# Node work around the last layer of a graph network, as two programs over groups of five blocks

**Trace summary.** One profiled execution on the slowest core, in us unless ns is written; L12 is line 12 of the kernel. 1 busy time (PEld: TensorE's weight loads), 2 busy tenths in 40 slices (PEclk: granted clock), 3 DMA queues, 4 the chain that ended last, 5 costly groups with the idle time before them and its releaser, 6 DMA issues. The chain is left out here.

```text
span 5503.9 us, 75383 instructions
## 1 busy us (share of the span) xinstructions
PE 3333.6 (61%) x19022; PEld 2702.4 (49%) x19022; DVE 3268.6 (59%) x10933; ACT 1894.8 (34%) x4964; POOL 3490.1 (63%) x3528
## 2 busy tenths in 40 slices
PE   5877447777567775566636666466654667634433
PEld 4777435555345554445525555355543555523332
DVE  8766547777566766455555545354475888743435
ACT  1222157877334443344424444344441222100000
POOL 0677757775277772777637775677727777047773
PEclk9888667777777776555555555555565665655555
DMA  5333254444244442333323332333323443112222
GB/s 234 109 108 104 74 125 123 123 119 93 74 119 121 125 115 50 77 76 77 63 60 77 77 80 48 90 77 82 75 39 123 131 128 126 16 42 53 53 53 37
DMA packets 296577, 492.10 MB, mean 89 GB/s; under 512 B 118053, under 2 KB 202226, under 8 KB 290915
## 3 DMA queue, kind: packets, MB, share of 16 engines
q0 software_dynamic: 125952, 291.63, 22.0%
q1 hardware_dynamic: 170211, 195.66, 11.3%
HBM read 398.27 MB, written 88.83 MB: 89 GB/s over the span
## 5 line engine op out<-in xcount | busy, mean ns | idle before, releaser
L1018 PE MATMUL bank<-ring,O 128*128 128x264 f32 (+2 forms) x4400 | 1343.7, 462 | 467.7 <-DVE acc L919 445.7
L919 DVE TENSOR_TENSOR acc<-acc,bank 128x264 f32 (+2 forms) x2200 | 758.4, 345 | 1118.2 <-PE bank L1018 878.1
L1018 PEld LDWEIGHTS bank<-ring,O 128*128 128x128 f32 x4400 | 986.3, 282 | 739.4 <-DVE acc L919 586.7
L1064 ACT ACTIVATE Otmp<-iota_f,meta 128x128 bf16<-128x128 f32 x2200 | 694.3, 386 | 0.0
L863 POOL DMA_INDIRECT ring<-table_l0b,meta x440 | 464.9, 1057 | 261.0 <-POOLq L1687 127.2
L1369 POOL DMA_INDIRECT ring<-table_l,meta x440 | 415.5, 944 | 322.8 <-ACTq L1358 189.0
L863 POOL DMA_INDIRECT ring<-table_l0a,meta x440 | 468.7, 1065 | 194.0 <-issue 123.7
L863 POOL DMA_INDIRECT ring<-table_l1a,meta x440 | 435.8, 991 | 227.2 <-issue 121.6
L1184 POOL DMA_INDIRECT ring<-table_l,meta x440 | 422.7, 961 | 243.7 <-issue 131.7
L863 POOL DMA_INDIRECT ring<-table_l0c,meta x440 | 429.4, 976 | 232.0 <-issue 117.6
L258 POOL DMA_INDIRECT sorted_edges<-rec,dest x416 | 405.8, 976 | 262.9 <-DVE dest L333 136.6
(11 more groups left out here) (345 smaller groups left out, 6778.1 us busy)
## 6 DMA issues: line engine op xcount, KB each, us to landing
ODT<-dst_onehots SPq DMA_DIRECT2D x105, 640.0 KB
sorted_edges<-padt SPq DMA_DIRECT2D x20, 1452.0 KB, 30.4
ring<-sorted_edges SPq DMA_DIRECT2D x21, 1320.0 KB, 6.2
evr<-in_edge_attr SPq DMA_DIRECT2D x51, 512.0 KB
ring<-table_l,meta POOLq DMA_INDIRECT x880
dst_onehots<-ODT SPq DMA_DIRECT2D x21, 640.0 KB, 3.7
ring<-table_l0a,meta POOLq DMA_INDIRECT x440
ring<-table_l0b,meta POOLq DMA_INDIRECT x440
```

Of the source, the lines that this page charges most:

```text
L919: v.tensor_tensor(a, a, psS[t % 3][:, 0:WS], ALU.add).then_inc(ac_done.h, 1)
L1018: pe.matmul(psS[t % 3][:, 0:WS], O[gq % 3][:, i % 4, :], ring[:, slot(c, i), 0:WS], start=True, stop=True).then_inc(sg_done.h, 1)
L1064: ins = a.activation(tmp[:, i, :], iota_f[:, :], ACT.Abs, scale=-1.0, bias=e_ld[:, t + i:t + i + 1])
```

**Starting point.**

| | us |
|---|---|
| median of 3 runs (5504.04 to 5511.67) | 5506.12 |
| the profiled execution | 5505.73 |
| its span in the trace | 5503.9 |
| PE / VectorE / ScalarE / GpSimd busy in the span | 3333.6 / 3268.6 / 1894.8 / 3490.1 |
| 4787.0 to 4810.0 (first `node_matmul`, 25 blocks): PE / VectorE / ScalarE busy | 15.44 / 16.23 / 8.15 |
| 5470.0 to 5495.0 (last relu, residual, layer norm): PE / VectorE / ScalarE busy | 0.00 / 23.08 / 0.23 |
| output store: issue begins | 5495.14 |

**Reference program.**

```python
def _L2_gnn_ref(x, ...):
    ...
    msg = a * (t @ Wv + bv)
    aggr = jax.ops.segment_sum(msg, dst, num_segments=N_NODES)
    return residual + jax.nn.gelu(aggr, approximate=False)

def _L3_gnn_ref(node_features, edge_index, W1, b1, W2, b2):
    src = edge_index[:, 0]
    tgt = edge_index[:, 1]
    messages = jax.nn.relu(node_features[src] @ W1.T + b1)
    agg = jax.ops.segment_sum(messages, tgt, num_segments=node_features.shape[0])
    return jax.nn.relu((agg + node_features) @ W2.T + b2)
...
x = _layernorm(x + _L2_gnn_ref(x, ...), axis=-1)
x = _layernorm(x + _L3_gnn_ref(x, edge_index_t, L3_gnn_W1, L3_gnn_b1, L3_gnn_W2, L3_gnn_b2), axis=-1)
return x
```

**Patch.** The node work between edge attention and the last layer becomes one program, `message_table`, and the work behind the last layer another, `result`. Both go through the 25 blocks in five groups of five, with the engines released group by group by semaphores. `GroupProjection` turns and multiplies five blocks at once, with a bias, where there is one, added on TensorE by a product with a row of ones; relu moves from VectorE to ScalarE, the clearing of `acc` too. The table and the output are stored in five parts. The six small loads of weights and biases are issued in edge attention, ahead of its own loads. `node_matmul`, `layernorm_into` and the separate passes go. `centred` (not changed) does the mean, the centring, the square and the variance of five blocks in six VectorE instructions.

```diff
-        def add_norm(src):
-            vector_part(lambda v: link(v, v.tensor_tensor(X[:, :, :], X[:, :, :], src, ALU.add)))
-            layernorm_into(X[:, :, :], X[:, :, :], Z[:, :, 0:D])
...
+        class GroupProjection:
+            def __init__(self, src, W, bias, first, xT5, steps):
+                self.src, self.W, self.bias, self.first, self.xT5 = src, W, bias, first, xT5
+                self.turned, self.kept, self.made, self.stored = steps
+                for x in steps:
+                    x.stage(NG5)
+            def place(self, base, i):
+                return bank[base + i // 4][:, i % 4 * P:(i % 4 + 1) * P]
+            def product(self, i):
+                return self.place(self.first + 2, i)
+            def products(self):
+                return (bank[self.first + 2][:, :].rearrange("p (k e) -> p k e", e=P), bank[self.first + 3][:, 0:P])
+            def turn(self, pe, g):
+                if g:
+                    pe.wait_ge(self.kept.h, self.kept.at(g - 1))
+                for i in range(GB5):
+                    ins = pe.transpose(self.place(self.first, i), self.src[:, g * GB5 + i, :], ident[:, :])
+                ins.then_inc(self.turned.h, 1)
+            def keep(self, a, g):
+                a.wait_ge(self.turned.h, self.turned.at(g))
+                if g:
+                    a.wait_ge(self.made.h, self.made.at(g - 1))
+                a.activation(self.xT5[:, 0:4, :], bank[self.first][:, :].rearrange("p (k e) -> p k e", e=P), ACT.Copy)
+                a.activation(self.xT5[:, 4, :], bank[self.first + 1][:, 0:P], ACT.Copy).then_inc(self.kept.h, 1)
+            def multiply(self, pe, g):
+                pe.wait_ge(self.kept.h, self.kept.at(g))
+                if g:
+                    pe.wait_ge(self.stored.h, self.stored.at(g - 1))
+                for i in range(GB5):
+                    ins = pe.matmul(self.product(i), self.xT5[:, i, :], self.W, start=True, stop=self.bias is None)
+                    if self.bias is not None:
+                        ins = pe.matmul(self.product(i), ones[0:1, 0:P], self.bias, start=False, stop=True)
+                ins.then_inc(self.made.h, 1)
+            def relu(self, a, g, to):
+                a.wait_ge(self.made.h, self.made.at(g))
+                four, one = self.products()
+                a.activation(to[:, g * GB5:g * GB5 + 4, 0:D], four, ACT.Relu)
+                a.activation(to[:, g * GB5 + 4, 0:D], one, ACT.Relu).then_inc(self.stored.h, 1)
...
+        def root_of(a, g):
+            x = small[:, 2, part5(g)]
+            a.wait_ge(s_var.h, s_var.at(g))
+            a.activation(x, x, ACT.Sqrt).then_inc(s_root.h, 1)
+        def variance_of(v, g):
+            x, var = centred(v, g)
+            v.tensor_scalar(var, var, EPS_LN, None, ALU.add).then_inc(s_var.h, 1)
+        def scaled_rows(v, g):
+            x, root = X[:, part5(g), :], small[:, 2, part5(g)]
+            v.wait_ge(s_root.h, s_root.at(g))
+            link(v, v.reciprocal(root, root))
+            v.tensor_tensor(x, x, bc(root, 2, D), ALU.mult).then_inc(s_norm.h, 1)
+        def message_table():
+            for x in (rows_ready, s_var, s_root, s_gelu, s_norm):
+                x.stage(NG5)
+            for x in (s_raw, s_tw):
+                x.stage(1)
+            table = nc.dram_tensor("table_l3", [NB * P, D], f32).ap()
+            values = GroupProjection(Yl, WA[:, 0, 0:D], None, 0, xT5[0], first_steps)
+            messages = GroupProjection(X, turnedW, brow[0:1, 2, 0:D], 4, xT5[1], second_steps)
+            share = own_z[:, :, 0:1]
             with nc.Block() as block:
                 @block.sync
                 def _(sp):
-                    load(sp, out[0:(NB - 1) * P, :].rearrange("(b p) c -> p b c", p=P), src[:, 0:NB - 1, :])
-                    load(sp, out[(NB - 1) * P:N, :], src[0:LASTN, NB - 1, :])
+                    for g in range(NG5):
+                        sp.wait_ge(messages.stored.h, messages.stored.at(g))
+                        sp.dma_start(table[g * GB5 * P:(g + 1) * GB5 * P, :].rearrange("(b p) c -> p b c", p=P),
+                                     Z[:, part5(g), 0:D]).then_inc(s_table, 16)
+                    table_count[0] += 16 * NG5
+                    sp.wait_ge(s_table, table_count[0])
+                @block.vector
+                def _(v):
+                    r = denominators(v, acc[:, :, D:D + 1], 1)
+                    link(v, v.tensor_tensor(share, acc[:, :, D:D + 1], r, ALU.mult))
+                    def average(g):
+                        v.tensor_tensor(Yl[:, part5(g), :], acc[:, part5(g), 0:D], bc(r[:, part5(g), 0], 2, D), ALU.mult).then_inc(
+                            rows_ready.h, 1)
+                    def with_bias(g):
+                        v.wait_ge(values.made.h, values.made.at(g))
+                        for i in range(GB5):
+                            b = g * GB5 + i
+                            ins = v.scalar_tensor_tensor(Z[:, b, 0:D], brow[:, 0, 0:D], share[:, b, :], values.product(i), ALU.mult, ALU.add)
+                        ins.then_inc(values.stored.h, 1)
+                    def normed(g):
+                        v.wait_ge(s_gelu.h, s_gelu.at(g))
+                        link(v, v.scalar_tensor_tensor(X[:, part5(g), :], X[:, part5(g), :], 2.0, Yr[:, part5(g), :], ALU.mult, ALU.add))
+                        variance_of(v, g)
+                    average(0)
+                    average(1)
+                    v.wait_ge(s_prep, prep_count[0])
+                    for s in range(NG5 + 2):
+                        if s < NG5:
+                            with_bias(s)
+                        if s >= 2:
+                            scaled_rows(v, s - 2)
+                        if 1 <= s <= NG5:
+                            normed(s - 1)
+                        if s + 2 < NG5:
+                            average(s + 2)
+                @block.tensor
+                def _(pe):
+                    pe.wait_ge(s_prep, prep_count[0])
+                    pe.transpose(bank[4][:, 0:P], WA[:, 1, 0:D], ident[:, :])
+                    pe.transpose(bank[4][:, P:2 * P], wrow[:, 0:D], ident[:, :]).then_inc(s_raw.h, 1)
+                    def value_rows(g):
+                        pe.wait_ge(rows_ready.h, rows_ready.at(g))
+                        values.turn(pe, g)
+                        values.multiply(pe, g)
+                    value_rows(0)
+                    pe.wait_ge(s_tw.h, s_tw.at(0))
+                    for s in range(NG5 + 2):
+                        if s + 1 < NG5:
+                            value_rows(s + 1)
+                        if s >= 2:
+                            pe.wait_ge(s_norm.h, s_norm.at(s - 2))
+                            messages.turn(pe, s - 2)
+                            messages.multiply(pe, s - 2)
+                @block.scalar
+                def _(a):
+                    def gelu(g):
+                        a.wait_ge(values.stored.h, values.stored.at(g))
+                        a.activation(Yr[:, part5(g), :], Z[:, part5(g), 0:D], ACT.Gelu).then_inc(s_gelu.h, 1)
+                    a.wait_ge(s_raw.h, s_raw.at(0))
+                    a.activation(turnedW, bank[4][:, 0:P], ACT.Copy)
+                    a.activation(WA[:, 1, D:2 * D], bank[4][:, P:2 * P], ACT.Copy).then_inc(s_tw.h, 1)
+                    values.keep(a, 0)
+                    for s in range(NG5 + 2):
+                        if s < NG5:
+                            gelu(s)
+                        if s + 1 < NG5:
+                            values.keep(a, s + 1)
+                        if 1 <= s <= NG5:
+                            root_of(a, s - 1)
+                        if s >= 2:
+                            messages.keep(a, s - 2)
+                            messages.relu(a, s - 2, Z)
+                        if s < NG5:
+                            a.activation(acc[:, part5(s), 0:D], ones[:, 0:1].unsqueeze(1).to_broadcast([P, GB5, D]), ACT.Copy, scale=0.0)
+            return table
+        def result():
+            for x in (rows_ready, s_var, s_root, s_norm):
+                x.stage(NG5)
+            sums = GroupProjection(Yl, WA[:, 1, D:2 * D], brow[0:1, 3, 0:D], 0, xT5[0], first_steps)
+            with nc.Block() as block:
+                @block.sync
+                def _(sp):
+                    for g in range(NG5):
+                        sp.wait_ge(s_norm.h, s_norm.at(g))
+                        b0, b1 = g * GB5, min((g + 1) * GB5, NB - 1)
+                        load(sp, out[b0 * P:b1 * P, :].rearrange("(b p) c -> p b c", p=P), X[:, b0:b1, :])
+                    load(sp, out[(NB - 1) * P:N, :], X[0:LASTN, NB - 1, :])
                     loaded(sp)
+                @block.vector
+                def _(v):
+                    def total(g):
+                        v.tensor_tensor(Yl[:, part5(g), :], acc[:, part5(g), 0:D], X[:, part5(g), :], ALU.add).then_inc(rows_ready.h, 1)
+                    def normed(g):
```

(86 more changed lines are left out.)

**After the run.** The edit hardly moved the run time (-0.32%).

The kernel after takes 5489.58 us (median of 7 runs, 5485.23 to 5493.49) against 5506.25 us for the kernel before (7 runs, 5504.04 to 5511.67). The ratio is 0.9968, with a 95% interval of 0.9957 to 0.998: faster by 0.3%, 17 us, where 44 were forecast. Its profiled execution took 5488.35 us with a span of 5486.5.

The account below looks back on a forecast made before the run. Nearly every microsecond saved in the two node stages comes off the end; ScalarE and its waits pace the middle, VectorE the tail. From 5506 us, 30 less in the middle and 14 in the tail gave 5462 us, range 5446 to 5480.

Parts of the forecast that it names:

- A group's ten matmuls with bias rows take about 4 us: Middle stage: ScalarE waits about 4 us a group for ten matmuls with bias rows, at 0.341 us a record, two a product.
- The middle is paced by ScalarE and its waits, 71 us: Last edge-attention matmul to last layer's first gather: ScalarE about 11 us a group, VectorE about 8; 71 us, 30 less.
- The tail is paced by VectorE, 6.6 us a group, 48 us: Behind the last layer: five VectorE groups 33 us, fill 10, start 1, last store 4.5; about 48 us, 14 less.
- The edge loop keeps its length and starts earlier: Between the two node stages: paced by 440 gathers at 1.25 us each, it keeps its length and only starts earlier.
- The last table store: End of the middle stage: the store is a fifth as large and takes about 4 us instead of 7.9.
- the early loads are hidden: Six loads ahead of edge attention's own cost up to 2 us of queue time, probably hidden behind its first gathers.
- Everything chained, 5536 us: Both node stages: engine waits chain steps without overlap, 22 us a group in middle, 14 in tail; chance of slower 0.02.

**Why the prediction was wrong.**

The measured time, 5489.6 us, lies outside the predicted 5446 to 5480. The direction was right; the gain was 17 us where 44 were forecast.

The main cause is the order of TensorE's products in the new programs. Each block's product with the weights (128 rows) is followed by a product of a single row of ones with the bias. At each change of the row count the next weight load begins only as the matmul before it ends, after 0.22 us without any load, and the start of one product then follows the last by 0.72 us in place of 0.43, both at a granted clock of 0.50. A group of five blocks takes 7.24 us on TensorE. With the same products in grouped order, written beside the result, a group took 4.87 us and the kernel 5468.3 us; alternating, in the same session, 5494.8 us: 26.5 us for the order alone. That is nearly the whole of the 27.3 us that the gain fell short of the forecast. With the bias added by a 128-row product with the identity, the same sum and as many products, the kernel took 5455.4 us, as fast within the intervals as with no bias at all (5452.7 us).

Point by point:

- **A group's ten matmuls with bias rows take about 4 us.** This is the step that failed: they took 7.24. The sum named a mean record of 0.341 us, two a product, which over ten products is 6.8 us, and put 4 in its place without saying why. The records do overlap: ten products of 128 rows each took 4.42 us at a granted clock of 0.50 and 2.33 at 1.00, so for equal rows 4 would have been near. But the record came from a stretch of 128-row products alone, at a granted clock of 0.75 to 0.80, and the new chain alternates 128 rows with one, at 0.50. Most of the miss is the alternation (7.24 against 4.42 at the same clock).
- **The middle is paced by ScalarE and its waits, 71 us.** The mechanism held for the groups that still have a gelu to do, and the size was off: the middle took 86.0 us, and ScalarE's relus waited 37.0 us for the bias products. Five groups at 7.24 in place of 4 us are 16 us, and it took 15 more than forecast. In the last two groups relu followed relu every 9.5 and 9.4 us, which is TensorE's pace, as in the tail. With the one-row products grouped (4.87 us a group) the middle took 72.0 us, so no other large term was missed; with 128-row biases and a higher clock it took 63.3. The table loads are a small part: with a copy in place of gelu the middle lost 6.1 us and the whole kernel no time that can be measured.
- **The tail is paced by VectorE, 6.6 us a group, 48 us.** It was paced by TensorE. Its program runs the transposes of a group (1.3 us) behind the products of the one before and then waits for ScalarE's copy (0.85), so with 7.24 us of products a group takes 9.42 us against VectorE's 6.5. The prediction had no sum for TensorE here; with its 4 us for the products that chain would be 6.2 us and VectorE would indeed set the pace, so this step fell with the one above. TensorE's lines make up 89.5% of the chain of waits from 5427 to 5475 us. Nearly all that going by groups of five blocks saved there, in passes, barriers and stores, was given back, and the tail fell only from 62.1 to 61.0 us. With the one-row products grouped it took 49.4 us. That is near the 48 forecast by luck, as TensorE still paced it at 7.05 us a group. Without the bias VectorE works on without a pause once started, 5.8 to 6.5 us a group, and the tail took 42.7 us, so the forecast's 48 was some 5 too long for a tail that VectorE paces; with 128-row biases it took 44.9.
- **The edge loop keeps its length and starts earlier.** Right: 562.9 us before, 563.1 after. The last table store was right too, 3.5 us from issue to the first gather in place of 7.9 (4 forecast). That the early loads are hidden is not shown: edge attention ended 1.5 us earlier in this profile, but between 4776 and 4791 us in profiles of kernels that are alike up to there, and no run put the loads back.
- **Everything chained, 5536 us.** This adverse case did not happen. VectorE, ScalarE and TensorE overlapped across groups in both programs: in the tail a group took 9.42 us, not 14.

The Trainium skill, "TensorE: Matmul & The Clock Gate", section "Step-by-step: what each phase is for", says that TensorE pulls a weight load ahead of matmuls in flight when the row groups don't conflict or the load goes to the background weights, and that the row count does not matter for its duration. The traces agree on the duration: the ten loads of five one-row products took 2.20 us and those of five 128-row products 2.21. They show loads pulled ahead between products of equal rows: one product's first load begins some 0.4 us before the modelled end of the matmul before it. That was lost where the row count changed, with less than 0.1 us in place of 0.4; which part of the engine holds the load back, no run here shows.

The order's share in the tail owes nothing to the clock: grouped and alternating, both kernels were granted 0.50 throughout it and differ there by 11.9 us. What stays open is the share of the clock in the rest. The kernels with no bias and with 128-row biases were granted more than 0.50 in the tail (0.67 and 0.71), those with one-row products 0.50. Between the 128-row biases and the grouped one-row ones lie 8.7 us in the middle and 4.6 in the tail; part of that is the faster clock, part the two changes of row count a group that are left, and no run separates them. Nor does a run show why the clock stayed down with one-row products.

**What to carry to other kernels.**

Adding a bias on TensorE with a single row of ones between full products is not a free rider: it doubled the number of products and also took away the overlap of weight loads at every change of row count, 7.24 us a group in place of 2.3. Add the bias by the identity over all 128 rows (5455.4 us in place of 5489.6), or keep products of equal row count together. The second was run only with the one-row products written beside the result; grouped products that do add the bias were not run. When work is moved to another engine, redo the sum of that engine's chain from records of the same pattern and at the clock it will be granted, not from a mean over a smoother stretch.

**What the runs showed of the hardware that was not expected.**

- In fp32 a product of 128 columns starts every 0.43 us at a granted clock of 0.50 (1.2 GHz) and every 0.22 us at 1.00 (2.4 GHz), when the row count stays the same (with the biases over 128 rows). When 128 rows and one row alternate it is 0.72 us (kernel after) and 0.42 us (with the copy in place of gelu, 4819.69 to 4821.77), so each change of row count costs about 0.3 us at the lower level and 0.2 at the higher one.
- A TensorE that was busy longer had the lower clock. In the tail of the kernel after it was busy 42.9 of 48 us and was granted 0.50 throughout; with the one-row products grouped, 30.5 of 35 us and 0.50; with 128-row biases, 22.4 of 32 us and 0.71 on average; with no bias, 15.0 of 30 us (5411 to 5441) and 0.67.
